# q and k in two float32r parts, each head in a half-height tile of the array; the ones rows by DMA

## The edit

q and k are split into two float32r parts, and three products of parts are stacked: 48 rows, with the shift rows 51. Two heads stand one above the other in a stack, at partitions 0 and 64, and each product uses one half of the array's height; in a slot `p1_unit` takes the half that `p2_unit` doesn't. The second part is VectorE's difference itself; the casts on ScalarE and the subtractions on GpSimd that made the second and third bf16 part are gone. The load of a group's stack takes four transfers in place of two, the save of a half four in place of six, and the shift rows two in place of three; the first stacks take twelve per group as before. The ones rows are written once by DMA from a small tile, not by a memset of GpSimd. The core of the diff:

```diff
-PARTS = 3
-Q_PARTS = (0, 1, 2, 0, 1, 0)
-K_PARTS = (0, 0, 0, 1, 1, 2)
-BLOCK_RUNS = ((0, 3), (3, 5), (5, 6))
+PARTS = 2
+Q_PARTS = (0, 0, 1)
+K_PARTS = (0, 1, 0)
 STACK = HD * len(Q_PARTS)
-SHIFTED = STACK + PARTS
+SHIFT_PARTS = 3
+SHIFTED = STACK + SHIFT_PARTS
+TILE = 64
+PAIRS = GH // 2
+P1_HEADS = (1, 0, 3, 2)
...
-MID_LAG = 3
-MID_AT = {divmod(g * SLOTS + slot + MID_LAG, SLOTS): u
-          for u, (g, slot, _) in SPARE.items() if u in ("Q0", "K0", "Q1", "K1")}
...
-        q_stack = sb("q_stack", [P, STEPS, GH, N], BF16)
-        k_stack = sb("k_stack", [P, STEPS, GH, N], BF16)
+        q_stack = sb("q_stack", [P, STEPS, PAIRS, N])
+        k_stack = sb("k_stack", [P, STEPS, PAIRS, N])
+        ones_rows = sb("ones_rows", [SHIFT_PARTS, N])
         probs = sb("probs", [P, 2, GH, PROB])
         v_ones = sb("v_ones", [P, TT, HEADS, VW])
-        parts = sb("parts", [P, 2, 2, PARTS, N], BF16)
-        rest = sb("rest", [P, 2, N])
+        parts = sb("parts", [P, 2, 2, PARTS, N], F32R)
...
-        scratch = nc.dram_tensor("stacks_dram", [2, 2, len(Q_PARTS), 2, HD, GH, N], BF16).ap()
+        scratch = nc.dram_tensor("stacks_dram", [2, 2, len(Q_PARTS), 2, 2, HD, PAIRS, N], F32).ap()
...
+            sp.wait_ge(s_ones_rows, 1)
+            for a in range(2):
+                sp.dma_start(k_stack[a * TILE + STACK:a * TILE + SHIFTED, :, :, :].rearrange("o g p n -> o (g p) n"),
+                             ones_rows[:, :].unsqueeze(1).to_broadcast([SHIFT_PARTS, STEPS * PAIRS, N])
+                             ).then_inc(s_ones_stack, 16)
...
             def first_stack(g):
...
                 for i, (u, stack, which) in enumerate((("Q0", q_stack, Q_PARTS), ("K0", k_stack, K_PARTS))):
-                    for part, done in enumerate((hi_done[u], mid_done[u], lo_done[u])):
+                    for part, done in enumerate((hi_done[u], read[u])):
                         sp.wait_ge(done, 1)
                         for s in range(len(which)):
-                            if which[s] == part:
-                                sp.dma_start(stack[s * HD:(s + 1) * HD, g, :, :],
-                                             parts[g * HD * GH:(g + 1) * HD * GH, i, 0, part, :]
-                                             ).then_inc(s_first_stack[g], 16)
+                            for a in range(2):
+                                if which[s] == part:
+                                    row, ch = a * TILE + s * HD, (2 * g + a) * HD * PAIRS
+                                    sp.dma_start(stack[row:row + HD, g, :, :],
+                                                 parts[ch:ch + HD * PAIRS, i, 0, part, :].bitcast(F32)
+                                                 ).then_inc(s_first_stack[g], 16)
...
-                    sp.dma_start(stack[0:STACK, g, :, :].rearrange("p h n -> p (h n)"),
-                                 scratch[i, g // 2, :, g % 2].rearrange("s d h n -> s d (h n)")
-                                 ).then_inc(stacked[g], 16)
+                    for a in range(2):
+                        sp.dma_start(stack[a * TILE:a * TILE + STACK, g, :, :].rearrange("r p n -> r (p n)"),
+                                     scratch[i, g // 2, :, g % 2, a].rearrange("s d p n -> s d (p n)")
+                                     ).then_inc(stacked[g], 16)
...
-                n = GH * TT
-                for i in range(PARTS):
-                    sp.dma_start(q_stack[STACK + i:STACK + i + 1, pg, :, :].rearrange("o h (q n) -> o (h q) n", n=P),
-                                 shift_T[i * n:(i + 1) * n, pg % 2, :]).then_inc(shift_loaded[pg], 16)
+                n = SHIFT_PARTS * PAIRS * TT
+                for a in range(2):
+                    sp.dma_start(q_stack[a * TILE + STACK:a * TILE + SHIFTED, pg, :, :
+                                         ].rearrange("i p (q n) -> i (p q) n", n=P),
+                                 shift_T[a * n:(a + 1) * n, pg % 2, :]).then_inc(shift_loaded[pg], 16)
...
-                    sp.wait_ge(lo_done[u], tv + 2)
-                    for lo, hi in BLOCK_RUNS:
-                        if i == 0:
-                            src = parts[:, i, half, Q_PARTS[lo]:Q_PARTS[hi - 1] + 1, :]
-                        else:
-                            part = K_PARTS[lo]
-                            src = parts[:, i, half, part:part + 1, :].to_broadcast([P, hi - lo, N])
-                        sp.dma_start(scratch[i, half, lo:hi].rearrange("s g d h n -> (g d h) s n"),
-                                     src).then_inc(saved[half], 16)
+                    sp.wait_ge(read[u], tv + 2)
+                    last_part = (Q_PARTS, K_PARTS)[i][2]
+                    words = parts[:, i, half, :, :].bitcast(F32)
+                    pair = words[:, 0:1, :].to_broadcast([P, 2, N]) if i == 0 else words
+                    sp.dma_start(scratch[i, half, 0:2].rearrange("s g a d p n -> (g a d p) s n"),
+                                 pair).then_inc(saved[half], 16)
+                    sp.dma_start(scratch[i, half, 2:3].rearrange("s g a d p n -> (g a d p) s n"),
+                                 words[:, last_part:last_part + 1, :]).then_inc(saved[half], 16)
...
                 for kb, at in (((0, 0),), ((1, 0),), ((2, 0), (3, 2 * P)))[j]:
+                    row, p = h % 2 * TILE, h // 2
                     last = nc.tensor.matmul(ps[:, at:at + N - kb * P],
-                                            lhsT=k_stack[0:SHIFTED, pg, h, kb * P:(kb + 1) * P],
-                                            rhs=q_stack[0:SHIFTED, pg, h, kb * P:N], start=True, stop=True)
+                                            lhsT=k_stack[row:row + SHIFTED, pg, p, kb * P:(kb + 1) * P].bitcast(F32R),
+                                            rhs=q_stack[row:row + SHIFTED, pg, p, kb * P:N].bitcast(F32R), start=True, stop=True)
...
-                    last = nc.tensor.matmul(ps[:, at:end], lhsT=q_stack[0:STACK, g, h, qb * P:(qb + 1) * P],
-                                            rhs=k_stack[0:STACK, g, h, 0:(qb + 1) * P], start=True, stop=True)
+                    row, p = P1_HEADS[h] % 2 * TILE, P1_HEADS[h] // 2
+                    last = nc.tensor.matmul(ps[:, at:end],
+                                            lhsT=q_stack[row:row + STACK, g, p, qb * P:(qb + 1) * P].bitcast(F32R),
+                                            rhs=k_stack[row:row + STACK, g, p, 0:(qb + 1) * P].bitcast(F32R),
+                                            start=True, stop=True)
...
-            def mid_part(t, tv, u):
-                i, half = (0 if u[0] == "Q" else 1), int(u[1])
-                act.wait_ge(read[u], tv + 2)
-                nc.scalar.copy(parts[:, i, half, 1, :], rest[:, i, :]).then_inc(mid_done[u], 1)
...
-                    if half:
-                        dve.wait_ge(lo_done[u[0] + "0"], b1)
-                    elif works(t):
-                        dve.wait_ge(lo_done[u[0] + "1"], tv + 1)
-                    nc.vector.tensor_tensor(rest[:, i, :], ps[:, :], parts[:, i, half, 0, :], ALU.subtract
+                    nc.vector.tensor_tensor(parts[:, i, half, 1, :], ps[:, :], parts[:, i, half, 0, :], ALU.subtract
...
+            nc.gpsimd.memset(ones_rows[:, :], 1.0).then_inc(s_ones_rows, 1)
...
-            def low_part(t, tv, u):
-                i, half = (0 if u[0] == "Q" else 1), int(u[1])
-                pool.wait_ge(mid_done[u], tv + 2)
-                nc.gpsimd.tensor_tensor(parts[:, i, half, 2, :], rest[:, i, :], parts[:, i, half, 1, :],
-                                        ALU.subtract).then_inc(lo_done[u], 1)
...
-            own(nc.gpsimd.memset(k_stack[STACK:P, :, :, :], 1.0))
...
-        return w.reshape(w.shape[0], STEPS, GH, HD).transpose(0, 1, 3, 2).reshape(w.shape)
+        return w.reshape(w.shape[0], STEPS, PAIRS, 2, HD).transpose(0, 1, 3, 4, 2).reshape(w.shape)
```

More of the change, by code:

```diff
@@ L26 @@
 BF16 = mybir.dt.bfloat16
+F32R = mybir.dt.float32r
 ALU = mybir.AluOpType
@@ L152, in build @@
         causal = sb("causal", [P, N])
[L153 to L157, removed]
+        max_row = sb("max_row", [P, 2, 2, PAIRS * TT])
+        max_rest = sb("max_rest", [P, 2, PAIRS * TT])
+        max_rest2 = sb("max_rest2", [P, 2, PAIRS * TT])
+        shift = sb("shift", [P, 2, 2, SHIFT_PARTS, PAIRS * TT], BF16)
+        shift_T = sb("shift_T", [SHIFT_PARTS * GH * TT, 2, P])
         stats = sb("stats", [P, 2, TT, 6])
@@ L193, in build @@
         hi_done = {u: sem(f"{u}_hi") for u in ("Q0", "K0", "Q1", "K1")}
-        mid_done = {u: sem(f"{u}_mid") for u in ("Q0", "K0", "Q1", "K1")}
-        lo_done = {u: sem(f"{u}_lo") for u in ("Q0", "K0", "Q1", "K1")}
         saved = [sem(f"saved{h}") for h in range(2)]
@@ L227, in build @@
         s_ones = sem("s_ones")
+        s_ones_rows = sem("s_ones_rows")
+        s_ones_stack = sem("s_ones_stack")
         s_first_stack = [sem(f"s_first_stack{g}") for g in range(2)]
-        WRITES = 2 * len(BLOCK_RUNS)
+        WRITES = 4
+        LOADS = 2 * 2
```

(50 more changed lines are left out.)

## The program it belongs to

```python
q = proj(Wq); k = proj(Wk); v = proj(Wv)            # 16 heads x 16 channels
scores = (q_r @ k_r + q_i @ k_i) / sqrt(8)
scores = where(tril, scores, -inf)
probs = softmax(scores, axis=-1)
out = (probs @ v) @ Wo
x = x + ga * out
```

## The kernel as it stood

| what | us |
|---|---|
| time, median of 3 runs (lowest, highest) | 465.42 (465.22, 466.32) |
| span of the profiled execution | 461.9 |
| TensorE (PE) busy | 395.9 (86%) |
| VectorE (DVE) busy | 343.3 (74%) |
| ScalarE (ACT) busy | 292.0 (63%) |
| GpSimd (POOL) busy | 206.9 (45%) |

### One profiled run, no edit

One profiled execution on the slowest core, in us unless ns is written; L12 is line 12 of the kernel. 1 busy time (PEld: TensorE's weight loads), 2 busy tenths in 40 slices (PEclk: granted clock), 3 DMA queues, 4 the chain that ended last, 5 costly groups with the idle time before them and its releaser, 6 DMA issues. The chain is left out here.

```text
span 461.9 us, 9637 instructions
## 1 busy us (share of the span) xinstructions
PE 395.9 (86%) x2844; PEld 200.2 (43%) x2844; DVE 343.3 (74%) x1360; ACT 292.0 (63%) x606; POOL 206.9 (45%) x395
## 2 busy tenths in 40 slices
PE   2656786999899998999899989998999899989735
PEld 2332422344444554455445544545454445443323
DVE  5667585688898879887988888888888698851122
ACT  1240382677587768776787768785878486757311
POOL 6341243255455545455544644564555335425310
PEclk9985597999999999999999999999999999998985
DMA  3135345235532373327422662256325632100000
GB/s 120 40 103 182 131 139 202 99 104 179 197 116 99 123 243 139 102 94 240 180 92 92 205 221 99 92 180 227 103 82 170 220 106 80 56 3 25 23 1 23
DMA packets 48727, 56.95 MB, mean 123 GB/s; under 512 B 5688, under 2 KB 42552, under 8 KB 48696
## 3 DMA queue, kind: packets, MB, share of 16 engines
q1 hardware_dynamic: 48696, 56.58, 36.4%
HBM read 28.91 MB, written 25.69 MB: 118 GB/s over the span
## 5 line engine op out<-in xcount | busy, mean ns | idle before, releaser
L775 DVE CUSTOM_DVE_ANT_0 sq<-sq,causal 128x512 f32<-128x512 f32 (+3 forms) x512 | 241.2, 512 | 57.4 <-PE sq L444 55.2
L580 ACT ACTIVATE probs<-st 128x384 f32<-128x384 f32 (+1 forms) x384 | 197.3, 530 | 97.7 <-PE st L421 94.5
L421 PE MATMUL st<-q_stack,k_stack 99*128 99x512 bf16 (+3 forms) x512 | 136.8, 309 | 24.4 <-DMA q_stack<-shift_T 13.9
L444 PE MATMUL sq<-k_stack,q_stack 96*128 96x512 bf16 (+3 forms) x512 | 136.6, 311 | 9.7 <-DMA k_stack<-parts 3.7
L421 PEld LDWEIGHTS st<-q_stack,k_stack 99*128 99x128 bf16 x512 | 42.6, 98 | 127.4 <-ACT probs L580 81.1
L459 PE MATMUL po<-probs,v_ones 128*32 128x512 f32 (+3 forms) x1024 | 96.9, 453 | 0.9 <-POOL probs L939 0.9
L939 POOL TENSOR_SCALAR_AFFINE_SELECT probs<-probs 128x512 f32<-128x512 f32 x128 | 77.8, 635 | 44.3 <-PEq L546 44.3
L775 DVE DVE_READ_ACCUMULATOR2_ANT max_row<- 128x1 f32 x512 | 73.3, 143 | 0.0
L444 PEld LDWEIGHTS sq<-k_stack,q_stack 96*128 96x128 bf16 x512 | 45.6, 100 | 35.4 <-DVE max_row L775 14.5
L954 POOL TENSOR_TENSOR parts<-rest,parts 128x512 bf16<-128x512 f32 x32 | 37.0, 1157 | 39.7 <-ACT parts L675 39.7
L918 POOL TENSOR_SCALAR shift<-max_row 128x16 bf16<-128x16 f32 x32 | 8.3, 259 | 67.8 <-PEq L552 67.3
(11 more groups left out here) (90 smaller groups left out, 411.8 us busy)
## 6 DMA issues: line engine op xcount, KB each, us to landing
stacks_dram<-parts SPq DMA_DIRECT2D x30, 384.0 KB, 3.2
q_stack<-stacks_dram SPq DMA_DIRECT2D x30, 384.0 KB
k_stack<-stacks_dram SPq DMA_DIRECT2D x30, 384.0 KB
stacks_dram<-parts SPq DMA_DIRECT2D x30, 256.0 KB, 3.5
stacks_dram<-parts SPq DMA_DIRECT2D x30, 128.0 KB, 3.6
x_in<-in_x_dram SPq DMA_DIRECT2D x8, 256.0 KB, 2.8
x_res<-in_x_dram SPq DMA_DIRECT2D x8, 256.0 KB, 2.7
out_dram<-y SPq DMA_DIRECT2D x8, 256.0 KB, 2.7
```

The source lines that it names most:

```text
L421: last = nc.tensor.matmul(ps[:, at:at + N - kb * P], lhsT=k_stack[0:SHIFTED, pg, h, kb * P:(kb + 1) * P], rhs=q_stack[0:SHIFTED, pg, h, kb ...
L444: last = nc.tensor.matmul(ps[:, at:end], lhsT=q_stack[0:STACK, g, h, qb * P:(qb + 1) * P], rhs=k_stack[0:STACK, g, h, 0:(qb + 1) * P], sta ...
L580: nc.scalar.activation(probs[:, pg % 2, h, lo:hi], st_bank[slot % ST][:, 0:hi - lo], ACT.Exp, scale=SCALE).then_inc(exp_done, 1)
L775: last = nc.vector.tensor_tensor_reduce(out=row, in0=row, in1=causal[:, N - (qb + 1) * P:N], scale=1.0, scalar=LOWEST, op0=ALU.add, op1=AL ...
```

## Forecast, written ahead of the run

TensorE was taken to set the pace (45.10 of 47 us busy). Per 100 us, up to 19 gained less 11 for shape changes left 8, counted as 5: 18 us over 355 us, so 447 us, range 430 to 480.

## Timing with the edit

The edit cost 27.4% of the run time.

The changed kernel takes 594.21 us (median of 4 runs, 589.64 to 605.59), the kernel before 465.87 us beside it: a ratio of 1.274, with an interval of 1.265 to 1.282. Medians are over all executions of a kernel, while a ratio compares only those within 1.5% of the kernel's fastest. The forecast was 447 us, with 480 us as the upper end of its range.

The account below looks back on a forecast made before the run.

Parts of the forecast that it names:

- The start issues as many stack transfers as before, so it stays: At the kernel's start, the number of stack transfers is unchanged, so the time of the start was to stay the same.
- If a float32r column costs what a bf16 one does: Condition on the score products in TensorE: equal cost per column, bf16 being 0.44 ns, for up to 19 us per 100.
- The rival that priced a column at two cycles: Score products: float32r at two cycles a column eats the overlap, shape changes remain, about 500 us; slower overall had 32%.
- Changes of the array's shape: Around full-height products: some 38 units in 100 us, an estimated 0.3 us each for both changes, take back 11 us.
- Up to 19 us of 100 come free: A slot's two score products, 38 us per 100, overlap in opposite halves of the array, saving up to 19 us.
- The casts and subtractions as off the path: Dropped casts on ScalarE (5.5 us per 100) and subtractions on GpSimd were said to lie off the path.

## Review

### Why the prediction was wrong

The forecast of 447 us was a sum: a gain where the two score products of a slot overlap in the array, less a loss where the array changes between half and full height.

**The main cause.** The loads that bring the stacks from DRAM became narrow. A load's outermost dimension is the number of blocks of parts: six before, three after (in their place came twice as many loads). The share of the 16 DMA engines during loads fell with it from 0.38 to 0.19, and a group's stack took about 10.0 us in place of 5.5 us, for the same bytes. The small transfer of the shift rows is issued behind the loads on the same queue, came up to 5.9 us late, and TensorE waited for it: 52.7 us in all, against 18.7 us. With loads and saves made wide, still four loads a group, and the products left as changed, no such wait was left and the kernel took 496.7 us in place of 594.2 us (1.051 times the kernel before, in place of 1.274); and cutting the loads of the kernel before into such narrow halves, with nothing else changed, took it from 466.4 to 547.1 us. With the loads wide but the saves at an outermost dimension of 4, the share in the saves was 0.26 and the kernel took 645.3 us. By the Trainium skill, DMA: Bandwidth & Descriptors, "Why a DMA increments its semaphore by 16 and not by 1", a transfer runs on the largest number of engines, up to 16, that divides the slowest dimension on both of its sides. The traces agree: 0.19, 0.26 and 0.38 stand for 3, 4 and 6 of 16 engines, and with 48 rows outermost the share is 1.08.

**The clock made it dearer.** The wait grew by 34 us, the time by 128 us. When TensorE stood still its clock fell from 1.00 to 0.50, and with half-height float32r products it stayed there for long stretches in which TensorE shows itself busy nearly all the time, 208 to 241 us in one case. The mean clock was 0.742, against 0.880 in the kernel before with narrow loads, whose waits are longer (91.8 us). With wide transfers nothing waited for the shift rows any more, and the clock was still low: 0.865 to 0.878 on the mean in the three quickest runs, 484.7 to 491.1 us, and in the slowest, 511.6 us, it stood at 0.50 from 56 to 118 us. Widening these products to the full height, one after the other (they then add up the scores of two heads, which makes the run a measure of time alone), brought the mean clock to 0.961 to 0.965 and the time to 475.2 to 477.7 us. So once the transfers were wide, half height and overlap together cost some 11 us on balance, by the quickest runs. That edit takes away the half height and the overlap of the two products at once, so which of the two counts stays open; and since the same half-height pairs in bf16, with half the bytes, took 443.9 and 455.6 us at mean clocks of 0.908 and 0.882, the type plays a part that wasn't told apart either.

**"The start issues as many stack transfers as before, so it stays".** This is the step that failed. It was the only sentence of the prediction on transfers; it counted those of the first stacks, and left out the loads that recur for every group, whose number and shape the diff changes. So the transfers stood in the sum at nothing, without a reason, and with them the waits on the shift rows, 18.7 us before; measured were 52.7 us of waits, and a kernel that is nearly 100 us quicker when its transfers are wide.

**The clock taken as given.** All terms were priced at the full clock, which the stretch from 107 to 415 us of the kernel before had. That a new halt would be paid a second time through the clock was not counted.

**"If a float32r column costs what a bf16 one does".** The forecast took this as its condition, and as far as the records show it holds. At the full clock two products of 512 columns start 0.22 us apart in the kernel before, and 0.23 us apart in the quickest pairs at full height with wide transfers (start, length, instruction; first before, then float32r):

```profile
131.38 0.39 PE L421 MATMUL st<-q_stack,k_stack 99*128 99x512 bf16 x1
131.60 0.38 PE L444 MATMUL sq<-k_stack,q_stack 96*128 96x512 bf16 x1
```

```profile
131.53 0.39 PE L434 MATMUL st<-q_stack,k_stack 115*128 115x512 f32 x1
131.76 0.40 PE L459 MATMUL sq<-k_stack,q_stack 115*128 115x512 f32 x1
131.99 1.02 PE L538 MATMUL spare<-mixed,w_rest 128*128 128x512 f32 x2
```

That is 0.43 and 0.45 ns a column. The mean lengths are mixed: the products for the maxima took 396 ns for 512 columns and 344 ns for 384, so 0.41 ns a column, but those for the exponentials 514 and 422 ns, so 0.72 ns; that these wait for a weight load wasn't tried. The rival that priced a column at two cycles, with about 500 us, would need 0.45 us for 512 columns and is not what happened, near as its time is to that of the run with wide transfers.

**Changes of the array's shape.** The forecast took back 11 us in 100 for them, at 0.3 us each. They don't show where it read them, before the products with v: the idle time there, put down to issuing alone, was 5.5 us in 20 cases after, against 8.5 us in 27 before. Before the weight loads of the score products such idle time rose from 4.9 us in 18 cases, as the row of the kernel before shows, to 11.9 us in 23, part of it at the lower clock:

```profile
PEld st L421 <- issue: 4.9, 18, 0.6
```

No run priced the changes alone, so this term stays open.

**"Up to 19 us of 100 come free".** This was to be the gain from the overlap of the two score products. The overlap is there: at 194.38 us both products of a slot start in the same moment, as these lines of the changed kernel show (start, length, instruction).

```profile
194.38 0.50 PE L436 MATMUL st<-q_stack,k_stack 51*128 51x512 f32 x1
194.38 0.50 PE L460 MATMUL sq<-k_stack,q_stack 48*128 48x512 f32 x1
194.72 0.33 PE L436 MATMUL st<-q_stack,k_stack 51*128 51x384 f32 x1
```

The next product starts 0.34 us after the pair, where two products one after the other took 0.44 us before: a gain, but not the half. Each product shows longer than it did: with wide transfers and the clock at 1.00, 486 ns for 512 columns in place of 387 ns. Its weight load takes 184 ns in place of 97 ns, a term that the sum didn't have; the row of the kernel before, from 122 to 174 us:

```profile
L421 PEld LDWEIGHTS st<-q_stack,k_stack 99*128 99x128 bf16 x68 | 5.6, 97 | 16.1 <-ACT probs L580 10.0 <-issue 3.3 <-DMA q_stack<-shift_T 2.2
```

In these 52 us 17 heads pass with wide transfers, as many as before. So none of the gain showed in the pace, even where no transfer is waited for and the clock is full. By the Trainium skill, TensorE: Matmul & The Clock Gate, "Weight-path perf modes — Fast Weight Load (FWL) and DoubleRow", the fast way of loading 128 weights is not for FP32. The traces agree as far as they go, with 191 ns for 128 columns of float32 weights, 184 to 190 ns for float32r, of which the page says nothing, and 94 to 98 ns for bf16. That the longer weight load is what ate the gain, and what makes the 11 us by which the kernel with full height and wide transfers still trails the kernel before, is argued from these rows and was not tried alone. With bf16 in the same tiles the 443.9 and 455.6 us lie around the 447 us of the forecast, but that kernel moves half the bytes, so it doesn't bear out the sum.

**The casts and subtractions as off the path.** ScalarE's busy time fell from 292.0 to 280.1 us and GpSimd's from 206.9 to 163.3 us; no run tested what that was worth.

### What to carry to other kernels

When a change splits a stack or adds a dimension, read the outermost dimension of every transfer, not only its bytes and count, and look at the DMA share while it runs: a plateau at 3/16 or 4/16 named the fault here. A small transfer that an engine waits for should not stand behind bulk ones on the same queue, or the bulk must be fast (no run here put it on another queue). A halt of TensorE can be paid again through its clock, so price a late transfer with what the clock does after it.

### What was not expected of the hardware

TensorE's clock stayed at 0.50 while TensorE showed 61.08 of 62 us busy, with half-height float32r products and no transfer to wait for (in the slowest run with wide transfers); the same products at full height ran at a mean clock of 0.962. And four narrow transfers issued one behind the other on one queue didn't spread over more engines: the share stayed at 0.19 to 0.20, at 77 to 79 GB/s.
